# A two-layer recurrent attention and mixture-of-experts kernel: routing steps, row scatters and load order rearranged

**Profile.** One profiled execution on the slowest core, in us unless ns is written; L12 is line 12 of the kernel. 1 busy time (PEld: TensorE's weight loads), 2 busy tenths in 40 slices (PEclk: granted clock), 3 DMA queues, 4 the chain that ended last, 5 costly groups with the idle time before them and its releaser, 6 DMA issues.

```text
span 1733.1 us, 49769 instructions
## 1 busy us (share of the span) xinstructions
PE 1639.5 (95%) x19353; PEld 1180.7 (68%) x19353; DVE 986.4 (57%) x2079; ACT 986.4 (57%) x2043; POOL 827.0 (48%) x906
## 2 busy tenths in 40 slices
PE   7899999999999999999999899899889999999996
PEld 5444555555547999998777566565557999996664
DVE  6788998777762222223999676454443222226786
ACT  6666766676664444445555465555555444445774
POOL 7333587877773555553122102656553555552332
PEclk9999999999999999999999899999999999999999
DMA  9900003000006777873342100111112223323433
GB/s 317 416 9 2 10 30 96 29 25 29 28 30 183 228 233 229 231 232 107 110 145 68 52 3 14 39 38 38 37 36 58 87 86 94 86 64 90 118 106 93
DMA packets 172423, 170.05 MB, mean 98 GB/s; under 512 B 20800, under 2 KB 139584, under 8 KB 169248
## 3 DMA queue, kind: packets, MB, share of 16 engines
q1 hardware_dynamic: 151440, 128.76, 24.7%
q0 software_dynamic: 16832, 34.64, 5.8%
q10 hardware_dynamic: 3920, 3.46, 0.7%
HBM read 97.16 MB, written 69.63 MB: 96 GB/s over the span
## 4 chain that ended last, share of the span: by engine, by line
PE 84%; issue 5%; DVE 4%; ACT 3%; POOL 3%; DMA 1%; another core or an unknown queue 0%; SPq 0%; ACTq 0%; DVEq 0%; POOLq 0%
PE ps L1800 14%; PE ps L1791 13%; PE ps L1594 11%; PE ps L1618 5%; PE ps L1750 4%; PE ps L1685 4%; PE ps L1558 4%; PE ps L1722 4%; PE ps L1839 3%; PE ps L1754 3%; PE ps L1827 3%; PE ps L1559 3%; PE ps L1731 3%; ACT s_PX L854 2%; PE ps L1689 2%
## 5 line engine op out<-in xcount | busy, mean ns | idle before, releaser
L597 POOL DMA_INDIRECT xd<-s_XN,s_slots x256 | 250.7, 979 | 132.5 <-issue 73.3
L788 ACT ACTIVATE s_S<-ps 128x512 f32<-128x512 f32 x384 | 209.2, 595 | 152.5 <-PE ps L1594 143.6
L1455 DVE TENSOR_TENSOR s_PP<-ps,s_S 128x1024 f32<-128x1024 f32 x192 | 234.5, 1221 | 87.8 <-PE ps L1594 53.8
L1594 PE MATMUL ps<-s_QM,s_KK 32*128 32x512 f32 x1536 | 242.6, 644 | 7.3 <-ACT s_S L788 4.3
L854 ACT ACTIVATE s_PX<-ps,s_scl 128x1024 f32<-128x1024 f32 x128 | 135.6, 1110 | 196.7 <-PE ps L1731 196.7
L1305 DVE TENSOR_REDUCE s_RS<-ps 128x8 f32<-128x1024 f32 x128 | 150.7, 1219 | 152.3 <-PE ps L1689 143.4
L614 POOL DMA_INDIRECT yd<-s_Y,s_to x142 | 135.9, 957 | 137.7 <-DVE s_to L1392 100.3
L869 ACT ACTIVATE s_HH<-ps,s_LG 128x256 f32<-128x256 f32 x284 | 123.2, 473 | 137.2 <-PE ps L1791 137.2
L630 POOL TENSOR_SCALAR_AFFINE_SELECT s_S<-s_S 128x1024 f32<-128x1024 f32 x128 | 140.2, 1095 | 126.5 <-ACT s_S L788 120.0
L614 POOL DMA_INDIRECT yd<-s_XN,s_to x128 | 122.5, 957 | 131.4 <-DVE s_to L1392 104.3
L869 ACT ACTIVATE s_XN<-ps,s_b1s 128x256 f32<-128x256 f32 x256 | 112.9, 473 | 126.5 <-PE ps L1791 122.4
(11 more groups left out here) (222 smaller groups left out, 3022.8 us busy)
## 6 DMA issues: line engine op xcount, KB each, us to landing
s_W<-in_up_w SPq DMA_DIRECT2D x71, 256.0 KB
s_W<-in_down_w SPq DMA_DIRECT2D x71, 256.0 KB
s_X<-xd SPq DMA_DIRECT2D x135, 132.0 KB
xd<-s_zero SPq DMA_DIRECT2D x16, 1056.0 KB, 18.1
s_YG<-yd SPq DMA_DIRECT2D x32, 256.0 KB, 3.7
s_XN<-yd SPq DMA_DIRECT2D x32, 256.0 KB, 3.6
yd<-s_zero SPq DMA_DIRECT2D x7, 1056.0 KB, 28.0
s_DBt<-in_down_b SPq DMA_DIRECT2D x71, 64.0 KB
```

Source lines behind the costliest of these rows:

```text
L597: e.indirect_dma_start(out=xd, out_offset=bass.IndirectOffsetOnAxis(ap=m.slots[:, k, i:i + 1], axis=0), in_=m.XNp[:, i, 0:C + 1], in_offse ...
L788: e.mul(m.S1[u % 3][:, t * 512:(t + 1) * 512], m.PA[:, t * 512:(t + 1) * 512], 1.0 / 64.0).then_inc(s.ev1, 1)
L1455: e.tensor_tensor(m.PP[u % 4][:], m.PB[u % 2], m.S1[u % 3][:], ALU.mult).then_inc(s.prod, 1)
L1594: return e.matmul(out, m.KK[k][32 * r:32 * r + 32, kind, kc * P:(kc + 1) * P], m.QM[k][32 * r:32 * r + 32, kind, :, qc * P:(qc + 1) * P], ...
```

**Starting point.**

- median of 3 runs: 1734.32 us (1733.69 to 1735.15)
- profiled execution: time, span: 1734.32 us, 1733.1 us
- TensorE matmul busy: 1639.5 us (95%)
- VectorE / ScalarE / GpSimd busy: 986.4 / 986.4 / 827.0 us
- chain of waits that ended last: TensorE 84%, issue 5%, VectorE 4%, ScalarE 3%, GpSimd 3%, DMA 1%
- mean granted TensorE clock: 0.99

**Computes.**

```python
xn = _layernorm(x, axis=-1)
s = _L0_attn_ref(xn, ...)           # 16 heads of 8; projections, rotary, causal s1/D * s2/D, times v
# _L0_ffn_ref: 8 experts, 2 per token
scores = jax.nn.sigmoid(xf @ gate_w + bias)
top_scores, top_idx = jax.lax.top_k(scores, K)
up = jnp.einsum('th,ehi->tei', xf, up_w) + up_b
hact = jax.nn.gelu(up, approximate=False)
eo = jnp.einsum('tei,eih->teh', hact, down_w) + down_b
combined = jnp.einsum('teh,te->th', eo * 0.1, w)
...
x = x + s * g
# second layer: strided softmax attention; 8 experts, 2 per token, capacity 2048
```

**Modification.** Four things move. (1) W0 and the table `cs` are loaded after all eight blocks of x, not after the second. (2) The routing takes eleven steps between u = 25 and 57 instead of twelve, with two at u = 37 and two at u = 49; the running sums over experts move ahead of the first rank product's use. The slots are ready at u = 51, not 57. (3) The scatters begin at u = 54, not 58, and the last of them stands at u = 182, not 188. (4) In the expert stage the weights of tile i+4 are issued before the rows of tile i+4; before, the rows of tile i+5 went ahead of the weights of tile i+4.

```diff
@@ route_step
-        return {25: 1, 27: 1, 31: 1, 33: 1, 37: 1, 39: 1, 43: 1, 45: 1, 49: 1, 51: 1, 55: 1, 57: 1}.get(u, 0)
+        return {25: 1, 27: 1, 31: 1, 33: 1, 37: 2, 39: 1, 45: 1, 49: 2, 51: 1}.get(u, 0)
@@ scatter_steps
-    for u in range(58, NU):
+    for u in range(53, NU):
@@ expert_rows
-    load(4)
     for i in range(x.n):
-        if i + 5 < x.n:
-            load(i + 5)
         if n == 0 and 1 <= i < x.n - 4:
             expert_weights(e, m, s, i + 4)
+        if i + 4 < x.n:
+            load(i + 4)
@@ sync_program
     for k in range(8):
         e.dma_start(m.XN[:, 8 * k:8 * k + 8, :], m.xv[:, 8 * k:8 * k + 8, :]).then_inc(s.x[k], 16)
-        if k == 1:
-            e.dma_start(m.W0, a["w0"][:, 0:8 * P].rearrange("c (m n) -> c m n", m=8)).then_inc(s.w0, 16)
-            e.dma_start(m.cs[:], a["c_cs"]).then_inc(s.w0, 16)
+    e.dma_start(m.W0, a["w0"][:, 0:8 * P].rearrange("c (m n) -> c m n", m=8)).then_inc(s.w0, 16)
+    e.dma_start(m.cs[:], a["c_cs"]).then_inc(s.w0, 16)
@@ route_dve
         yield
+        o.wait()
+        o.mark(e.tensor_copy(base[:, 1, :], base[:, 0, :]))
+        for q in range(1, E):
+            o.wait()
+            o.mark(e.tensor_tensor(base[:, 1, q:q + 1], base[:, 1, q:q + 1], base[:, 1, q - 1:q], ALU.add))
+        ...
+        yield
     o.wait()
     for k in range(2):
-        if layer == 0 and k == 1:
-            o.mark(e.tensor_copy(base[:, 1, :], base[:, 0, :]))
-            ...
-            yield
         half = ex[:, k * NT:(k + 1) * NT, :]
...
         o.mark(e.tensor_reduce(sf[:], ex, AX.X, ALU.add))
-        yield
```

More of the change, by code:

```diff
@@ L1091, in route_dve @@
         yield
+        o.wait()
[3 more added lines that the diff above has]
+            o.mark(e.tensor_tensor(base[:, 1, q:q + 1], base[:, 1, q:q + 1], base[:, 1, q - 1:q], ALU.add))
+        o.wait()
+        o.mark(e.tensor_tensor(base[:, 2, :], base[:, 1, :], base[:, 0, :], ALU.subtract))
+        o.wait()
+        o.mark(e.tensor_scalar(base[:, 2, :], base[:, 2, :], float(SL), None, ALU.mult))
+        yield
     o.wait()
     for k in range(2):
-        if layer == 0 and k == 1:
-            o.mark(e.tensor_copy(base[:, 1, :], base[:, 0, :]))
[L1096 to L1102, removed]
-            yield
         half = ex[:, k * NT:(k + 1) * NT, :]
```

**Outcome.** New time over old: 1.0059, so slower.

The changed kernel takes 1746.11 us (median of 4 runs, 1744.06 to 1747.9), the kernel before 1734.74 us: a ratio of 1.0059, 95% interval 1.0045 to 1.0074. It is slower by about 10 us, outside the range of the prediction.

The account below looks back on a forecast made before the run. TensorE, busy 95% of the span, was taken as the bound, so only its idle time and clock mattered. Start +2.5, last batch's hole -1.5 and experts +1 gave +2 us: 1736 us, range 1729 to 1743 us.

Parts of the forecast that it names:

- the rows of the expert tiles: Expert stage: row loads issued 3.9 us before use mostly fit; occasional stalls of a few tenths over 71 tiles, +1 us.
- the routing: First attention: the same VectorE and GpSimd work, placed differently off the limiting engine; zero, give or take 1 us.
- the hole: TensorE's idle before the product at 520.80 us, costing about 5 us; one chance in three that it goes: -1.5 us.
- it mostly fits: Expert stage: 3.9 us for a row load of 708 KB with its weights, which began 5.4 us earlier, mostly suffices.
- The start: First loads: projection (0, 0) waits for W0 until near 22.2 us, 1.5 us lost, clock 1 to 2 more; about +2.5 us.
- The reason given against it: Last batch of the first attention: earlier batches had the same scatter pattern and no hole, so one chance in three.
- this pair: Routing and scatters in the first attention: moved work zero, give or take 1 us, and the last batch's hole -1.5 us.

**Why the prediction was wrong.**

The kernel became slower by 0.59% (1.0045 to 1.0074), about 10 us, with a median of 1746.11 us; 1736 us and a range up to 1743 us had been forecast. The main cause is that the rows of the expert tiles were asked for too late. The sign of every stage but the routing was as forecast; the sizes were off most for the expert rows, the routing and the idle stretch near the end of the first attention ("the hole").

**The main cause, the rows of the expert tiles, was seen and priced seven times too low.** The prediction found that a row load would be issued 3.9 us before TensorE turns the tile, wrote that 708 KB mostly fit into that, and allowed 1 us in all. With this load order alone in the kernel before, the time rose by 7.3 us (ratio 1.0042, 1.0030 to 1.0054). A tile normally takes 3.73 us; 17 of 66 took more than 3.85 us and up to 4.80, where none did before, and the excess adds up to 9.1 us. The change had cut the lead from the issue of a tile's rows to its turn from 11.8 us to 4.6 us (medians). With the weights still issued first but the rows five tiles ahead, which gives a lead of 8.1 us, the time is that of the kernel before (ratio 1.0001) and every tile takes 3.73 us. So the short lead is the cause, and not the order as such. The step that failed is the one from "it mostly fits" to a small cost: a few tenths now and then became a wait or a late start in a quarter of the tiles, and TensorE, busy throughout this stage before (230.0 of 230 us from 560 us on), was idle for 4.9 us of the same stretch with the changed order. The DMA engines were 77% busy there in the kernel before; that this is why some rows came late is argued, not shown. The six row buffers that could have caught it were not used to their depth.

**The start: the mechanism held, the size was a little short.** Forecast was that the projection would wait for its matrix until about 22.2 us, the values of block 1 start near 23.2 us, and the clock cost 1 to 2 us behind the idle time, +2.5 us in all. Those 1 to 2 us were taken from eight matmuls behind the hole that took 3.39 us instead of 1.14, which is not the clock alone: a single one took 1.06 us instead of 0.59, and the last four started 1.3 us after the first, when ScalarE had freed their bank. The trace after shows the projection at 22.16 us, released by the table loaded last; the values at 23.13 us; and their sixteen matmuls at 3.69 us against 2.12, with a granted clock of 0.66 from 22 to 27 us. The page "DMA: Bandwidth & Descriptors" of the Trainium skill, section "Queues, rings and completion order", says that each DMA engine consumes a queue's descriptors in ring order; the trace agrees, as the last block of x landed at 20.21 us, the matrix issued behind it at 20.84 and the table at 22.12. With this part alone the kernel lost 3.3 us (1.0007 to 1.0031). VectorE's 1.9 us wait for x fell to 0.5 us, but that brought nothing: TensorE stood at the projection, which its program has ahead of the values.

**The routing was put at zero, and cost 4.7 us.** That this work is placed off the limiting engine was taken for a reason that it costs nothing, and this step failed. VectorE does no more work, but two steps in one unit hold it for 3.3 us (154.38 to 157.69 us) where a unit lasts about 2.4 us, and TensorE then waits for the product and for the rotary step that frees its bank. The trace with the routing alone in the kernel before shows +2.0 us at the unit with the first doubled step and +1.3 us at the second, and 2.9 us net of what came back between and behind them. Timed alone the routing cost 4.7 us (ratio 1.0027, 1.0014 to 1.0040); where the other 1.8 us went is open.

**The hole went, which had been given one chance in three.** The hole is the 3 us in which TensorE stood near the end of the first attention, between the products of units 187 and 188 of 192. All five traces of kernels with scatters up to u = 188 have a TensorE gap of 3.0 to 3.1 us there: the kernel before, and it with the matrix and table loaded late, with either reordering of the expert loads, or with the new routing. Three kernels whose scatters end at u = 182 (the changed one, and routing and scatters alone) or at u = 168 have none. Making the scatters alone end early gave 5.3 us (ratio 0.9970, 0.9959 to 0.9981), as the 5 us read from the gap and the slow matmuls behind it. The reason given against it, that earlier batches had the same scatters and no hole, missed a difference: in other batches GpSimd waits for, and computes, a query sum between the scatters, but in the last batch there is none, and four scatters run end to end (timeline of GpSimd, kernel before):

```profile
515.82 0.97 POOL L597 DMA_INDIRECT xd<-s_XN,s_slots  x1 [0.16 <-issue]
517.10 0.95 POOL L597 DMA_INDIRECT xd<-s_XN,s_slots  x1 [0.31 <-issue]
518.36 0.96 POOL L597 DMA_INDIRECT xd<-s_XN,s_slots  x1 [0.30 <-issue]
519.62 0.95 POOL L597 DMA_INDIRECT xd<-s_XN,s_slots  x1 [0.30 <-issue]
```

That this run of four is what stops the others is argued, not shown, since only the place of the scatters was varied. A smaller stop of the same kind stands in all eight traces, with three scatters end to end: one product of VectorE comes 3.9 to 4.1 us after the one before it, where the same step took 2.4 to 2.6 us in the batch before, with three scatters end to end as well. It is the product behind the 116th scatter (the 117th in the kernel with seven to a batch), at u = 178, 172 or 160. So it moved with the scatters, and their count may matter as much as their density.

The records show TensorE as the engine that stopped first: the scores that ScalarE waited for in the hole are recorded as ended at 517.75 us, but their signal came at 520.04 us, where it otherwise follows within some 0.02 us, and ScalarE and VectorE each started 0.02 us after their signals from TensorE. What held TensorE stays open.

**The sum.** The parts timed alone in the kernel before give +3.3, +7.3 and, for routing and scatters together, -1.2 us: +9.4 us or 0.54% against 0.59% measured, inside its interval. The early scatters paid for the routing and little more. That this pair came out near the -1.5 us forecast for it is luck: a routing put at 0 that cost 4.7 us and a hole put at -1.5 us that gave about 5 to 6 us cancelled.

**What to carry to other kernels.**

A load in a loop should be judged by its lead before its use against the slowest case, not the average: here, with the DMA engines three quarters busy and the consumer the limiting engine, leads of 11.8 and 8.1 us cost nothing, and one of 4.6 us, one tile less, cost 0.4%. Where an engine works through its program in order, as TensorE did at the projection, a load is as urgent as the first instruction that stands ahead of other ready work and needs it, and idling there cost a second time here in clock (sixteen matmuls in 3.69 us instead of 2.12). Side work on an engine with slack is not free when two pieces meet in one unit: 3.3 us of VectorE's time in a unit of about 2.4 us cost 1.3 to 2.0 us. Spread it, and don't double it.

**What the runs showed of the hardware.**

- At the end of the first attention TensorE, ScalarE and VectorE all stood still for 3 to 4.5 us around four indirect DMA issues of GpSimd end to end (TensorE 3.0 us, ScalarE 3.7 us, VectorE 4.5 us). TensorE's matmuls signalled 2.3 us after their recorded end, and the other two waited for that. The gap of 3 us was there in all five traces with these scatters, and in none of the three without; a smaller stop, of about 1.5 us, follows some 116 scatters in all eight.
- Behind that hole eight matmuls took 3.39 us at a granted clock of 0.50, against 1.14 us at full clock. One of them took 1.06 us against 0.59; the rest is a wait of the last four for ScalarE.
- The same kernel varied by 7 us over 30 runs (1733.17 to 1740.16 us), and its mean granted clock from 0.985 to 0.991, mostly lower in the longer runs. The smallest difference told from noise was 3.3 us, with 10 runs against 30.
